# A vision tower on one core: loops written out, carried values kept in buffers used by turns, the first pair's row sums begun one stage earlier

## The chip, the cores and the metric

The kernel runs on 1 core of one Trainium2 chip. The metric is the device time of one execution in microseconds (us). Engines are called as the profile calls them: PE (matmuls), PEld (its weight loads), DVE (VectorE), ACT (ScalarE), POOL (GpSimd), SP (SyncE, which only issues transfers here).

## The reference

A two-layer transformer tower over 16 images of 64x64 pixels with 64 channels, f32. Cut to what matters:

```python
h = tok(x)                                  # 8x8 windows pooled by attention: 64 tokens of 64 channels an image
h = h + attn0(layernorm(h))                 # one-head attention with a relative bias
h = h + memory(layernorm(h))                # product-key memory, 8 heads
h = h + attn1(layernorm(h))                 # differential attention, 2 x 8 heads, gated
h = h + ffn(layernorm(h))                   # router picks 31 of 64 tokens

# memory: two times 64 keys a head, 16 best of each, the 16 best of the 256 sums
scores, idx = top_k(key scores, 16)         # for each half of the key
final, pick = top_k(scores0[:, None] + scores1[None, :], 16)
w = softmax(final)
k, v = sum(w * keys_table[ind]), sum(w * values_table[ind])   # 16 rows of 4096 for each token and head
out = causal_softmax(q @ k.T) @ v @ Wo
```

## The kernel before, in words

Two images make a pair: 128 tokens, one for each partition. The 8 pairs (p = 0 to 7) go through six parts, and each engine's program has a function for its share of each part.

- `front(p)` does tok, the first attention and the memory's queries. On DVE it begins with `qsum` (L1119, the window sums of the input) and ends with `xn_f` (L1108). On PE it begins with L545, which needs DVE's `qT`; `prob_a` is turned and summed in L570 to L596, and L600 and L601 make the tokens `h_f` (added up on DVE in L1167).
- `search(p)` finds the 16 picks of each head on DVE, and ends by writing the row numbers `idx_stage` (L1268), a bias `bias_next` and the pick weights `w_next` (L1272).
- The gather of a pair runs on POOL: it copies `idx_stage` to `idx_live` (L505), then issues 96 indirect DMAs (L521), each fetching one table row for each of the 128 tokens, in 6 chunks of 16. This covers 6 of the 8 heads. The ring `gath` holds 3 chunks. A half chunk waits for the semaphore `row_parts_free` until PE has taken the half chunk that lay there three chunks before.
- `rows(p)` is that taking (called a take here): 8 matmuls a half chunk on PE (L678) into `sums`, weighted by `w_live`, which DVE spreads from the pick weights once for three chunks (L1326). "Take 1.0" below means the first half of chunk 1.
- `dense(p)` handles the other 2 heads by scoring all 4096 rows, in 16 pieces: a score on DVE (L1346, from `dist`), an exponential on ACT (L1062), a mask and product on DVE (L1339), transposes on PE (L840), a copy on ACT (L870), products on PE (L832).
- `back(p)` does the memory's attention, the second attention, the router and the output.

Each engine's program interleaves the parts by hand. `in_turns` lets each part do one step a turn, and `paced` says how many steps a part does in each turn. The DVE program is, in short:

```python
in_turns(front(0), second()); keep(1); shift(1)
in_turns(search(0, 0))
in_turns(front(1), paced(search(0, 1), PACE))                                # stage 1
...
in_turns(front(2), paced(search(1), PACE), rows(0, ROWS_AT_0), dense(0))     # stage 2
pass_weights(2); carry(0); shift(2); keep(3)
with eng.Fori(1, pairs - 2) as i:                                            # five iterations
    in_turns(front(i + 2), dense(i), paced(search(i + 1, room=BB[2]), EVEN), back(i - 1), rows(i))
    pass_weights(i + 2); carry(i); shift(i + 2); keep(i + 3)
in_turns(search(pairs - 1), back(pairs - 3), rows(pairs - 2), dense(pairs - 2))
in_turns(back(pairs - 2), rows(pairs - 1), dense(pairs - 1))
in_turns(back(pairs - 1))
```

So while pair i+2 is in front, pair i+1 is searched for, pair i's rows are taken, and pair i-1 is in back. `Fori` is a loop of the hardware: one copy of the code, with registers for addresses and semaphore counts, and a branch back at the end of an iteration. PE and ACT have the same loop; POOL has one of 3 iterations with 2 gathers each, SP one for the loads of the input.

As one copy of the code can name only one buffer, what a pair carries along is copied on by DVE between iterations: `pass_weights` copies `w_next` to `w_mid`, `bias_next` to `dbias` and `dist_next` to `dist` (L1363 to L1365), `carry` and `shift` pass `h` and its normed transpose `xcT` through `h_mid` to `h_b` (L1378, L1379, L1370, L1371), and `keep` fills `h_next` and `xcT_next` (L1355, L1356). PE's `back` waits for the semaphore `carried_over`, DVE's `rows` for `pick_weights_passed_on`.

Of the kernel before, what the change touches and what calls it, by code (L numbers as in the profile page):

```python
# [25 lines left out]
P = 128  # L26
# [26 lines left out]
ROWS_AT_0 = (2, 4, 6, 8, 11)  # L53
# [67 lines left out]
def vit_tower_kernel(nc, a, out):  # L121
    pairs = a["xw"].shape[0] // P
    with ExitStack() as ctx:
# [65 lines left out]
        h_f = sb("h_f", [P, C])  # L189
# [17 lines left out]
        xcT = sb("xcT", [C, P])  # L207
# [21 lines left out]
        h_next = sb("h_next", [P, C])  # L229
        xcT_next = sb("xcT_next", [C, P])  # L230
        h_mid = sb("h_mid", [P, C])
        xcT_mid = sb("xcT_mid", [C, P])
        w_mid = sb("w_mid", [P, ROWS])
        idx_live = sb("idx_live", [P, 2, ROWS], U32)
        w_next = sb("w_next", [P, ROWS])

        dsim = sb("dsim", [P, 2, ND, NKEY])
        dist_next = sb("dist_next", [P, 2, ND, NKEY])
        dist = sb("dist", [P, 2, ND, NKEY])
        bias_next = sb("bias_next", [P, ND])  # L240
        dbias = sb("dbias", [P, ND])
# [10 lines left out]
        xcT_b = sb("xcT_b", [C, P])  # L252
        h_b = sb("h_b", [P, C])
# [110 lines left out]
        s_dl = sem("distances_passed_on")  # L364
# [21 lines left out]
        s_wm = sem("pick_weights_passed_on")  # L386
# [3 lines left out]
        s_rot = sem("carried_over")  # L390
        s_keep = sem("kept_for_later")
        s_shift = sem("shifted_on")
# [90 lines left out]
        def _(eng):  # L483
# [9 lines left out]
            with eng.Fori(1, pairs) as p:  # L493

                eng.wait_ge(s_ya, 2 * p)
                load_x(p)

        @block.gpsimd
        def _(eng):
# [40 lines left out]
        def _(eng):  # L540
            def front(p):
# [93 lines left out]
                for m in range(4):  # L635
                    ins = eng.matmul(FB[0][:, m * P:(m + 1) * P], w_pk[:, m * P:(m + 1) * P], xcT[:, :],
                                     start=True, stop=True)
# [65 lines left out]
            def back(p):  # L703

                eng.wait_ge(s_rot, p + 1)
                eng.nop(nofuse=True)
                for h in range(NH):
                    ins = eng.matmul(BB[1 + h // 4][0:C, h % 4 * P:(h % 4 + 1) * P], w_q2[:, h * C:(h + 1) * C],
                                     xcT_b[:, :], start=True, stop=True)
# [158 lines left out]
        def _(eng):  # L868
# [3 lines left out]
            def front(p):  # L872
# [55 lines left out]
                copy(xcT[:, :], FB[1][0:C, 0:P], s_xctc)  # L928
# [126 lines left out]
            def dense(p):  # L1055
                first = isinstance(p, int) and p == 0
                for k in range(PIECES + 2):
                    if k < PIECES:
# [3 lines left out]
                        eng.activation(dense_e[:, :], dense_s[:, k % 3, :], ACT.Exp, bias=dbias[:, k // 8:k // 8 + 1])\  # L1062
# [23 lines left out]
            in_turns(front(1), paced(search(0, 1), PACE))  # L1086
# [4 lines left out]
            in_turns(front(2), paced(search(1), PACE), rows(0, ROWS_AT_0), dense(0))  # L1091
            with eng.Fori(1, pairs - 2) as i:
# [7 lines left out]
        def _(eng):  # L1100
# [9 lines left out]
            def front(p):  # L1110
                step = Steps(eng, n_front, FRONT_STEPS, p)

# [54 lines left out]
                step(eng.tensor_tensor(h_f[:, :], FB[0][:, 0:C], bo_r[:, :], ALU.add))  # L1167

                step((yield from norm(1, xn_f[:, :], h_f[:, :])))
# [23 lines left out]
                step(eng.tensor_tensor(h_f[:, :], h_f[:, :], o1[:, :], ALU.add))  # L1193
                (yield from norm(4, xn_f[:, :], h_f[:, :])).then_inc(s_xc, 1)
                step.end()

            def search(p, part=None, room=FB[1]):
# [61 lines left out]
                if part != 0:  # L1259
                    yield from last_pick(step, ds, hot_)  # L1260
# [8 lines left out]
                if part != 0:  # L1269
                    eng.wait_ge(s_lz, p + 1)  # L1270
                    eng.tensor_tensor(bias_next[:, :], fin[:, ds, TOPK - 1], lz[:, :], ALU.subtract)
                eng.tensor_copy(w_next[:, cols], room[:, 384:512][:, cols]).then_inc(s_search, 1)  # L1272
                step.end()

            def last_pick(step, ds, room):
# [18 lines left out]
                eng.tensor_tensor(dist_next[:, :, :, :], dsim[:, :, :, :], bc(star_v[:, :, :], [NKEY], [3]), ALU.subtract)  # L1294
# [353 lines left out]
```

## Time and profile before

| | |
|---|---|
| time, median of 3 runs | 1270.8 us (1267.38 to 1271.65) |
| the profiled execution's own time | 1270.48 us |
| its span on the core | 1268.7 us |
| mean clock of PE | 0.726 of full speed |
| tail after the loop's last iteration | 954.0 to 1268.7 us |

The span is what the trace covers, and the profiled execution's time is 1.8 us longer. Busy shares in the profile are means over the whole span; an engine may be the bound in one stage and idle in another. Times in rows are counted from the start of the span. A row's number in brackets is how long its engine sat idle ahead of it, and behind the arrow stands what ended that; "issue" means that the engine waited for nothing that the profile shows.

### The profile page before, as it was taken

What the parts mean: (1) busy time and instruction counts of PE and PEld (TensorE: products, weight loads), DVE (VectorE), ACT (ScalarE), POOL (GpSimd) and SP (SyncE); (2) the same over time, 40 slices, a digit from 0 to 9 for tenths busy, and PEclk for the clock granted to TensorE, in tenths of its full rate; (3) what the DMA queues carried; (4) which work ended last, traced back from release to release, by engine and by line L of the source; (5) the groups of instructions that cost most, each with busy time, mean ns of one, the idle gap of its engine ahead of it and who ended that gap; (6) DMA issues with size and microseconds to landing.
All of it is one profiled execution on the core that took longest, in us unless ns stands there. A gap on an engine that the chain in (4) does not pass through costs nothing.

```text
span 1268.7 us, 19719 instructions
## 1 busy us (share of the span) xinstructions
PE 769.5 (61%) x6088; PEld 594.7 (47%) x6088; DVE 831.4 (66%) x3241; ACT 448.1 (35%) x1316; POOL 781.1 (62%) x781
## 2 busy tenths in 40 slices
PE   3406245686666675766657665668576763766263
PEld 2304234465455544645446534555465553545242
DVE  4386588668777778758775878768788781453024
ACT  1202113255433443433533452344434531542032
POOL 0007606777677775777576766677577777777600
PEclk9656556797787787768877777778777776776655
DMA  8302424113311151115111231111111111111100
GB/s 315 133 2 71 160 67 158 61 47 122 113 41 50 52 184 34 48 51 182 37 46 45 91 141 35 47 51 51 35 49 50 49 49 53 50 51 53 50 1 1
DMA packets 31774, 92.91 MB, mean 73 GB/s; under 512 B 13904, under 2 KB 13904, under 8 KB 28368
## 3 DMA queue, kind: packets, MB, share of 16 engines
q0 software_dynamic: 24576, 50.38, 13.9%
q1 hardware_dynamic: 4496, 35.65, 7.3%
q10 hardware_dynamic: 2624, 6.04, 1.4%
q8 instruction: 24, 0.39, 0.1%
q14 instruction: 54, 0.44, 0.1%
HBM read 91.76 MB, written 0.26 MB: 73 GB/s over the span
## 4 chain that ended last, share of the span: by engine, by line
DVE 42%; PE 26%; issue 13%; POOL 13%; ACT 3%; DMA 1%; DVEq 1%; POOLq 0%; ACTq 0%; SPq 0%
POOL gath L521 13%; DVE dense_s L1346 4%; DVE dense_s L1339 3%; PE sums L678 2%; PE front L832 2%; DVE fidx L1248 2%; PE back L721 2%; DVE topi_u L1317 2%; DVE sims L1247 2%; PE front L596 2%; DVE qsum L1119 2%; DVE sims L1245 2%; DVE sims_b L1310 2%; DVE topi_u L1309 2%; PE front L549 2%
## 5 line engine op out<-in xcount | busy, mean ns | idle before, releaser
L521 POOL DMA_INDIRECT gath<-in_table,idx_live x768 | 778.1, 1013 | 319.2 <-issue 225.5
L832 PE MATMUL front<-dense_t,table_live 128*128 128x128 f32 x1024 | 186.4, 340 | 27.3 <-ACT dense_t L870 27.0
L832 PEld LDWEIGHTS front<-dense_t,table_live 128*128 128x128 f32 x1024 | 167.2, 245 | 56.4 <-ACT dense_t L870 33.5
L1062 ACT ACTIVATE dense_e<-dense_s,dbias 128x512 f32<-128x512 f32 x128 | 92.5, 723 | 191.0 <-DVE dense_s L1346 190.4
L678 PE MATMUL sums<-gath,w_live 128*32 128x128 f32 x1536 | 79.2, 345 | 73.6 <-DMA gath<-in_table,idx_live 58.4
L870 ACT ACTIVATE dense_t<-front 128x512 f32<-128x512 f32 x128 | 75.6, 591 | 67.8 <-PE front L840 67.4
L1339 DVE SCALAR_TENSOR_TENSOR dense_s<-dense_s,dense_e 128x512 f32<-128x512 f32 x128 | 88.2, 689 | 13.3 <-ACT dense_e L1062 12.3
L840 PE MATMUL front<-packed,dense_s 128*128 128x128 f32 x512 | 94.3, 316 | 0.0
L678 PEld LDWEIGHTS sums<-gath,w_live 128*32 128x32 f32 x1536 | 47.4, 133 | 92.7 <-DMA gath<-in_table,idx_live 56.7
L1346 DVE SCALAR_TENSOR_TENSOR dense_s<-dist 128x512 f32<-128x512 f32 x128 | 87.8, 686 | 4.0 <-PE front L840 3.8
L840 PEld LDWEIGHTS front<-packed,dense_s 128*128 128x128 f32 x512 | 75.8, 169 | 1.4 <-issue 1.4
L1393 DVE TENSOR_REDUCE max<-back 128x4 f32<-128x512 f32 x16 | 11.1, 691 | 82.1 <-PE back L721 81.0
L513 POOL COPY idx_live<-idx_stage 128x64 uint32<-128x64 uint32 (+1 forms) x2 | 0.9, 464 | 91.1 <-DVE idx_stage L1268 91.1
L730 PE MATMUL back<-packed,sp 128*128 128x128 f32 x64 | 16.3, 430 | 60.8 <-DVE sp L1399 60.7
L1018 ACT ACTIVATE sp<-back,max 128x128 f32<-128x128 f32 x128 | 45.0, 392 | 18.2 <-DVE max L1416 18.1
L1119 DVE TENSOR_REDUCE qsum<-xw 128x32 f32<-128x2048 f32 x16 | 35.9, 2280 | 17.2 <-issue 13.8
L870 ACT ACTIVATE sp<-back 128x512 f32<-128x512 f32 x32 | 18.3, 596 | 79.7 <-PE back L730 44.8
L730 PEld LDWEIGHTS back<-packed,sp 128*128 128x128 f32 x64 | 11.6, 217 | 64.1 <-DVE sp L1399 63.7
L775 PE MATMUL back<-k_exp,q3T 128*128 128x512 f32 x64 | 38.6, 689 | 0.0
L780 PE MATMUL back<-packed,k_exp 128*128 128x128 f32 x64 | 16.3, 410 | 35.3 <-DVE k_exp L1425 35.3
L1416 DVE TENSOR_REDUCE max<-back 128x4 f32<-128x512 f32 x32 | 21.1, 686 | 23.5 <-PE back L775 23.5
L545 PE MATMUL front<-qT,packed 128*128 128x64 f32 x16 | 5.2, 424 | 50.7 <-DVE qT L1126 50.7
(311 smaller groups left out, 1735.9 us busy)
## 6 DMA issues: line engine op xcount, KB each, us to landing
xw<-in_xw SPq DMA_DIRECT2D x16, 1024.0 KB, 6.7
xT<-in_xT SPq DMA_DIRECT2D x8, 2048.0 KB
gath<-in_table,idx_live POOLq DMA_INDIRECT x768, 2.5
packed<-in_packed ACTq DMA_DIRECT2D x1, 1665.5 KB, 20.5
packed<-in_packed ACTq DMA_DIRECT2D x1, 1434.5 KB, 12.0
packed<-in_packed ACTq DMA_DIRECT2D x1, 490.0 KB, 6.5
out_h<-out_sb ACTq DMA_DIRECT2D x8, 32.0 KB
table_live<-in_table SPq DMA_DIRECT2D x1, 0.5 KB, 26.7
```

Source lines behind the costliest of these rows:

```text
L521: eng.indirect_dma_start(gath[:, slot(c, k), :], None, a["table"], bass.IndirectOffsetOnAxis(idx_live[:, side, t:t + 1], axis=0))\
L678: ins = eng.matmul(sums[g:g + 32, c % 4 * P:(c % 4 + 1) * P], w_live[:, lo:lo + 32], gath[:, slot(c, k), :], start=(t % 4 == 0), stop=(t % ...
L730: ins = eng.transpose(BB[1 + h // 4][:, h % 4 * P:(h % 4 + 1) * P], s2[:, h * P:(h + 1) * P], ident[:, :])
L775: eng.matmul(BB[n % 3][:, :], q3T[:, m * P:(m + 1) * P], k_exp[:, m, half * 4:half * 4 + 4, :], start=False, stop=True).then_inc(s_s3, 1)
L832: ins = eng.matmul(FB[3][:, h * P:(h + 1) * P], table_live[:, h, j + m, :], dense_t[:, m * P:(m + 1) * P], start=(j + m == 0), stop=(j + m ...
L840: ins = eng.transpose(FB[2][:, m * P:(m + 1) * P], dense_s[:, (k - 2) % 3, m * P:(m + 1) * P], ident[:, :])
L870: eng.activation(o, i, ACT.Copy, scale=scale).then_inc(s, 1)
L1018: ins = eng.activation(s3[:, h, :], BB[h // 4 % 3][:, h % 4 * P:(h % 4 + 1) * P], ACT.Exp, bias=max3[:, h:h + 1], accum_out=sum3[:, h:h + 1])
L1062: eng.activation(dense_e[:, :], dense_s[:, k % 3, :], ACT.Exp, bias=dbias[:, k // 8:k // 8 + 1])\
L1119: ins = eng.tensor_reduce(qsum[:, n * 32:(n + 1) * 32], xw[:, n * 2048:(n + 1) * 2048].rearrange("p (w x) -> p w x", w=32), AX.X, ALU.add)
L1339: eng.scalar_tensor_tensor(sk, sk, 0.0, dense_e[:, :], ALU.is_ge, ALU.mult).then_inc(s_dw, 1)
L1346: eng.scalar_tensor_tensor(dense_s[:, k % 3, :].rearrange("p (b a) -> p b a", b=EIGHT), bc(dist[:, 0, h, :], [EIGHT], [1]), SECOND_MORE, b ...
```

## The change

It does three things.

1. The loops of PE, ACT, DVE, POOL and SP are written out: a Python loop emits each iteration's instructions one after the other, with fixed addresses and counts.
2. What a pair carries along lies in buffers used by turns: four for `h` and for `xcT`, two each for pick weights, `dist` and bias. The copies `keep`, `pass_weights`, `shift` and `carry` and their five semaphores are gone. PE's `back` waits for `xcT` itself and for the output of the pair before; DVE's `rows` and `dense` wait for the search.
3. Of the takes of pair 0 (`rows(0)`), those of chunks 0 and 1 and the first spread of `w_live` are done in stage 1, the rest in stage 2; and `dense(0)` starts 5 turns later in stage 2.

```diff
-ROWS_AT_0 = (2, 4, 6, 8, 11)
+ROWS_AT_0 = (8, 15, 20, 27, 30)
+SHARE_0 = (1,) * 19
+LATER = (0,) * 5 + (1,) * 24
...
-        h_f = sb("h_f", [P, C])
+        h_of = [sb(f"h{n}", [P, C]) for n in range(4)]
...
-            with eng.Fori(0, (pairs - 2) // 2) as n:
+            for n in range((pairs - 2) // 2):
                 for u in (1, 2):
                     gather(n * 2 + u, u % 2)
                     landed(n * 2 + (u - 1))
...
             def back(p):
 
-                eng.wait_ge(s_rot, p + 1)
-                eng.nop(nofuse=True)
+                eng.wait_ge(s_xctc, p + 1)
+                if p > 0:
+                    eng.wait_ge(s_out, p)
...
-            in_turns(front(1), paced(search(0, 1), PACE))
-            in_turns(front(2), paced(search(1), PACE), rows(0, ROWS_AT_0), dense(0))
-            with eng.Fori(1, pairs - 2) as i:
+            first_rows = rows(0, ROWS_AT_0)
+            in_turns(front(1), paced(search(0, 1), PACE), paced(first_rows, SHARE_0))
+            in_turns(front(2), paced(search(1), PACE), first_rows, paced(dense(0), LATER))
+            for i in range(1, pairs - 2):
                 in_turns(front(i + 2), dense(i), paced(search(i + 1, room=BB[2]), EVEN), back(i - 1), rows(i))
...
-                eng.wait_ge(s_wm, p + 1)
                 for n in range(2):
+                    eng.wait_ge(s_search, p + 2 if p > 0 else n + 1)
...
             def dense(p):
 
+                dist = dist_of[p % 2]
+                eng.wait_ge(s_search, p + 2)
...
-            in_turns(front(1), paced(search(0, 1), PACE))
-            pass_weights(1)
...
-            keep(2)
-            in_turns(front(2), paced(search(1), PACE), rows(0, ROWS_AT_0), dense(0))
-            pass_weights(2)
-            carry(0)
-            shift(2)
-            keep(3)
-            with eng.Fori(1, pairs - 2) as i:
+            in_turns(front(2), paced(search(1), PACE), first_rows, paced(dense(0), LATER))
+            for i in range(1, pairs - 2):
                 in_turns(front(i + 2), dense(i), paced(search(i + 1, room=BB[2]), EVEN), back(i - 1), rows(i))
-                pass_weights(i + 2)
-                carry(i)
-                shift(i + 2)
-                keep(i + 3)
```

On DVE, at the end of an iteration of the loop, this stands before, behind the write of `w_next`; after the branch comes `qsum` of the next pair.

```order
L1363 COPY w_mid<-w_next 128x96
L1364 COPY dbias<-bias_next 128x2
L1365 COPY dist<-dist_next 128x256
L1378 COPY h_b<-h_mid 128x64
L1379 COPY xcT_b<-xcT_mid 64x128
L1370 COPY h_mid<-h_next 128x64
L1371 COPY xcT_mid<-xcT_next 64x128
L1355 COPY h_next<-h_f 128x64
L1356 COPY xcT_next<-xcT 64x128
L1527 REGISTER_ALU
L1527 COMPARE_AND_BRANCH
```

At the same place on DVE after the change the search's last three writes (`w` is now one of two buffers) are followed by the next pair's `qsum`.

```order
L1261 CAST idx_stage<-back 128x96
L1264 TENSOR_TENSOR bias<-fin,lz 128x2
L1265 COPY w<-back 128x96
L1112 TENSOR_REDUCE qsum<-xw 128x32 x2
L1118 TENSOR_SCALAR q_bd<-qsum 64x64 x2
```

Nine copies, a register instruction and a branch have gone from between the two parts.

On PE, in the middle of stage 2 before the change: takes (L678), dense products and transposes (L832, L840), and the steps of `front(2)` that lead to the tokens (L596, L600).

```order
L678 MATMUL sums<-gath,w_live 32x128 x8
L832 MATMUL front<-dense_t,table_live 128x128 x4
L840 MATMUL front<-packed,dense_s 128x128 x4
L596 MATMUL front<-prob_a,packed 128x512 x2
L660 MATMUL front<-packed,fidx 64x64 x2
L660 MATMUL front<-packed,fidx 32x32 x4
L660 MATMUL front<-packed,fexp 64x64 x2
L660 MATMUL front<-packed,fexp 32x32 x4
L678 MATMUL sums<-gath,w_live 32x128 x8
L832 MATMUL front<-dense_t,table_live 128x128 x4
L840 MATMUL front<-packed,dense_s 128x128 x4
L600 MATMUL front<-packed,ctx_bd 128x64
```

The same place on PE after the change; L584 is what L596 was, L648 what L660 was, L588 what L600 was, L829 the dense transposes, L666 the takes, L821 the dense products.

```order
L577 MATMUL front<-packed,qk 128x128 x8
L584 MATMUL front<-prob_a,packed 128x512 x2
L648 MATMUL front<-packed,fidx 64x64 x2
L648 MATMUL front<-packed,fidx 32x32 x4
L648 MATMUL front<-packed,fexp 64x64 x2
L648 MATMUL front<-packed,fexp 32x32 x4
L588 MATMUL front<-packed,ctx_bd 128x64
L589 MATMUL front<-packed,q_bd 128x64
L829 MATMUL front<-packed,dense_s 128x128 x4
L666 MATMUL sums<-gath,w_live 32x128 x8
L821 MATMUL front<-dense_t,table_live 128x128 x4
```

The token matmuls L588 and L589 no longer stand behind a take and a dense piece, and no dense piece stands ahead of L584.

On DVE, at the end of stage 2 after the change, behind `xn_f`, the last step of `front(2)`: L1334 is the dense mask and product, L1341 the dense score. Rows that only repeat this pair are left out; in all five pairs and one L1334 stand here, where before one L1339 stood.

```order
L1099 TENSOR_SCALAR xn_f<-h,mv_f,std_f 128x64
L1334 SCALAR_TENSOR_TENSOR dense_s<-dense_s,dense_e 128x512
L1341 SCALAR_TENSOR_TENSOR dense_s<-dist 128x512
...
L1334 SCALAR_TENSOR_TENSOR dense_s<-dense_s,dense_e 128x512
L1112 TENSOR_REDUCE qsum<-xw 128x32 x2
```

Five dense pieces have moved from ahead of the front's end to behind it.

## Rows read from the trace of the kernel before

**Rows 1.** The page, first part: busy us (share) and instructions of each engine.
```profile
PE 769.5 (61%) x6088; PEld 594.7 (47%) x6088; DVE 831.4 (66%) x3241; ACT 448.1 (35%) x1316; POOL 781.1 (62%) x781
```

**Rows 2.** The page, chain of work that ended last, by engine.
```profile
DVE 42%; PE 26%; issue 13%; POOL 13%; ACT 3%; DMA 1%; DVEq 1%; POOLq 0%; ACTq 0%; SPq 0%
```

**Rows 3.** Waits: engine and line, what it waited for, us, times, longest.
```profile
POOL gath L521 <- PE sums L678: 83.8, 12, 38.8
...
DVE qsum L1119 <- issue: 13.8, 4, 3.5
```

**Rows 4.** Timeline of DVE, end of the first iteration: start, us, instruction, idle ahead.
```profile
397.04 0.25 DVE L1272 COPY w_next<-back 128x96 f32<-128x96 f32 x1
...
398.81 0.21 DVE L1356 COPY xcT_next<-xcT 64x128 f32<-64x128 f32 x1
402.48 4.48 DVE L1119 TENSOR_REDUCE qsum<-xw 128x32 f32<-128x2048 f32 x2 [3.45 <-issue]
```

**Rows 5.** Windows, qsum to qsum: from:to, length, busy by engine, PEclk, DMA.
```profile
268.20:402.50 134.30, 94.07 (x795) 74.13 (x793) 102.63 (x401) 59.09 (x173) 98.27 (x98) 0.80 0.25 80
402.50:539.10 136.60, 92.36 (x761) 72.63 (x761) 102.50 (x400) 55.77 (x164) 97.99 (x98) 0.78 0.24 77
539.10:680.80 141.70, 94.70 (x749) 73.73 (x753) 102.84 (x400) 55.71 (x164) 98.18 (x98) 0.75 0.23 75
680.80:818.90 138.10, 93.19 (x785) 72.32 (x773) 102.57 (x400) 56.03 (x166) 96.95 (x98) 0.77 0.24 77
```

**Rows 6.** Windows of PE alone around that boundary: busy, granted clock, DMA.
```profile
399.10:402.40 3.30, 3.08 (x46) 1.00 0.16 45
402.40:407.60 5.20, 0.00 (x0) 0.76 0.21 59
407.60:418.00 10.40, 9.85 (x68) 0.63 0.19 53
```

**Rows 7.** Timeline of POOL: pair 2's gather from start to the next pair's.
```profile
398.31 0.97 POOL L521 DMA_INDIRECT gath<-in_table,idx_live  x1 [0.86 <-POOL idx_live L505]
...
479.00 0.97 POOL L521 DMA_INDIRECT gath<-in_table,idx_live  x1 [0.30 <-issue]
487.96 0.95 POOL L521 DMA_INDIRECT gath<-in_table,idx_live  x1 [7.99 <-PE sums L678]
...
531.72 0.95 POOL L521 DMA_INDIRECT gath<-in_table,idx_live  x1 [0.30 <-issue]
533.78 0.26 POOL L505 COPY idx_live<-idx_stage 128x96 uint32<-128x96 uint32 x1 [1.11 <-DVE idx_stage L1268]
```

**Rows 8.** Timeline of DVE in stage 2.
```profile
221.39 0.69 DVE L1156 TENSOR_TENSOR q_exp<-front,packed 128x512 f32<-128x512 f32 x1 [3.35 <-PE front L596]
...
234.89 0.23 DVE L1167 TENSOR_TENSOR h_f<-front,packed 128x64 f32<-128x64 f32 x1 [4.77 <-PE front L601]
...
255.06 0.69 DVE L1339 SCALAR_TENSOR_TENSOR dense_s<-dense_s,dense_e 128x512 f32<-128x512 f32 x1 [0.34 <-ACT dense_e L1062]
...
257.15 0.69 DVE L1339 SCALAR_TENSOR_TENSOR dense_s<-dense_s,dense_e 128x512 f32<-128x512 f32 x1 [0.79 <-ACT dense_e L1062]
257.75 0.69 DVE L1346 SCALAR_TENSOR_TENSOR dense_s<-dist 128x512 f32<-128x512 f32 x1
...
264.75 0.33 DVE L1108 TENSOR_SCALAR xn_f<-h_f,mv_f,std_f 128x64 f32<-128x64 f32 x1
265.62 0.69 DVE L1339 SCALAR_TENSOR_TENSOR dense_s<-dense_s,dense_e 128x512 f32<-128x512 f32 x1 [0.54 <-ACT dense_e L1062]
```

**Rows 9.** Timeline of PE in stage 2, ahead of L600.
```profile
231.41 2.08 PE L832 MATMUL front<-dense_t,table_live 128*128 128x128 f32 x8
234.14 0.50 PE L600 MATMUL front<-packed,ctx_bd 128*128 128x64 f32 x2
```

**Rows 10.** Timelines of DVE behind the loop and of PE late in the tail.
```profile
954.19 2.12 DVE L1305 MAX8 top<-sims 128x8 f32<-128x64 f32 x16 [2.10 <-ACT sims L870]
...
1203.80 1.08 PE L678 MATMUL sums<-gath,w_live 128*32 128x128 f32 x16 [8.89 <-DMA gath<-in_table,idx_live]
```

More of the change, by code:

```diff
@@ L205, in vit_tower_kernel @@
         o1 = sb("o1", [P, C])
-        xcT = sb("xcT", [C, P])
+        xcT_of = [sb(f"xcT{n}", [C, P]) for n in range(4)]
         qpkT = q_exp[:, 0:512]
@@ L227, in vit_tower_kernel @@
         idx_stage = sb("idx_stage", [P, ROWS], U32)
[L229 to L233, printed above, removed]
         idx_live = sb("idx_live", [P, 2, ROWS], U32)
-        w_next = sb("w_next", [P, ROWS])
+        w_of = [sb(f"w{n}", [P, ROWS]) for n in range(2)]
         dsim = sb("dsim", [P, 2, ND, NKEY])
[L238 to L241, printed above, removed]
+        dist_of = [sb(f"dist{n}", [P, 2, ND, NKEY]) for n in range(2)]
+        bias_of = [sb(f"bias{n}", [P, ND]) for n in range(2)]
         lz = sb("lz", [P, ND])
@@ L492, in _ @@
             load_table(eng, 0)
-            with eng.Fori(1, pairs) as p:
+            for p in range(1, pairs):
                 eng.wait_ge(s_ya, 2 * p)
@@ L1085, in _ @@
             in_turns(search(0, 0))
-            in_turns(front(1), paced(search(0, 1), PACE))
+            first_rows = rows(0, ROWS_AT_0)
+            in_turns(front(1), paced(search(0, 1), PACE), paced(first_rows, SHARE_0))
             eng.wait_ge(s_search, 2)
@@ L1166, in front @@
                 eng.wait_ge(s_tok, p + 1)
-                step(eng.tensor_tensor(h_f[:, :], FB[0][:, 0:C], bo_r[:, :], ALU.add))
-                step((yield from norm(1, xn_f[:, :], h_f[:, :])))
+                step(eng.tensor_tensor(h[:, :], FB[0][:, 0:C], bo_r[:, :], ALU.add))
+                step((yield from norm(1, xn_f[:, :], h[:, :])))
                 step((yield from norm(2, hh[:, :], xn_f[:, :])))
@@ L1192, in front @@
                 step(eng.tensor_tensor(o1[:, :], o1[:, :], ln2b[:, :], ALU.add))
[L1193 to L1194 removed]
+                step(eng.tensor_tensor(h[:, :], h[:, :], o1[:, :], ALU.add))
+                (yield from norm(4, xn_f[:, :], h[:, :])).then_inc(s_xc, 1)
                 step.end()
@@ L1504, in _ @@
             in_turns(front(0), second())
-            keep(1)
-            shift(1)
             in_turns(search(0, 0))
-            in_turns(front(1), paced(search(0, 1), PACE))
-            pass_weights(1)
+            first_rows = rows(0, ROWS_AT_0)
+            in_turns(front(1), paced(search(0, 1), PACE), paced(first_rows, SHARE_0))
             eng.tensor_copy(ident_b[:, :], ident[:, :])
@@ L1520, in _ @@
             step.end()
-            keep(2)
-            in_turns(front(2), paced(search(1), PACE), rows(0, ROWS_AT_0), dense(0))
-            pass_weights(2)
-            carry(0)
-            shift(2)
-            keep(3)
-            with eng.Fori(1, pairs - 2) as i:
+            in_turns(front(2), paced(search(1), PACE), first_rows, paced(dense(0), LATER))
+            for i in range(1, pairs - 2):
                 in_turns(front(i + 2), dense(i), paced(search(i + 1, room=BB[2]), EVEN), back(i - 1), rows(i))
-                pass_weights(i + 2)
-                carry(i)
-                shift(i + 2)
-                keep(i + 3)
             in_turns(search(pairs - 1), back(pairs - 3), rows(pairs - 2), dense(pairs - 2))
-            pass_weights(pairs)
-            carry(pairs - 2)
-            shift(pairs)
             in_turns(back(pairs - 2), rows(pairs - 1), dense(pairs - 1))
-            carry(pairs - 1)
             in_turns(back(pairs - 1))
```

66 lines of the change are left out of this document (20 added, 46 removed).

## The prediction, made before the changed kernel was run

> **What bounds the kernel now.** The page's first part comes first: no engine is busy for more than 66% of the span, DVE 831.4 us, POOL 781.1, PE 769.5 [rows 1], so the time lies in how they hand work to each other. The chain that ended last runs 42% through DVE, 26% through PE, 13% through POOL, and 13% is "issue", in which nothing that is seen was waited for [rows 2]. POOL's part of the chain is the end, where it gathers for the last pairs; in the loop DVE's program sets the pace and PE answers it.
>
> The list of waits tells two things [rows 3]. POOL stands 83.8 us for PE's takes, 38.8 of it at once (pair 0, for its first take in stage 2), so POOL has room. And of all DVE's waits on "issue" there is one that counts: `qsum`, 13.8 us in 4 times. The loop has five iterations, so four branches back. The timeline shows one: `w_next` is written at 397.04 to 397.29, the nine copies end at 399.02, and `qsum` begins at 402.48 after 3.45 us of "issue" [rows 4]. From the end of `w_next` to the next `qsum` it is 5.2 us.
>
> What is lost there is more than DVE's time. PE runs dry, and its granted clock, 1.00 just ahead of the boundary, is 0.76 over the stretch without work and 0.63 over the 10 us behind it [rows 6] (0.50 would be the 1.2 GHz level throughout, 1.00 the 2.4 GHz level). Last I read each period from `qsum` to `qsum`: 134.3, 136.6, 141.7 and 138.1 us [rows 5]. Less 5.2 the bodies are 129.1, 131.4, 136.5 and 132.9. DVE is busy 102.5 to 102.8 in each, so they differ by waits. The first, the only one without such a gap ahead of it, is the shortest and has the highest clock, 0.80.
>
> **The boundaries.** Nine copies and the branch go; `qsum` follows the search's last write. The nine take 1.7 us (397.29 to 399.02) and the idle time 3.45; both lie on DVE between two parts for which PE and POOL wait. Why would written-out code not stall too? `qsum` has four such waits in the list and no other line of DVE has one of that kind near it [rows 3], though some 760 of DVE's instructions stand outside the loop in a row. So I count 4 x 5.2 = 20.8 us.
>
> The Trainium skill ("Advanced Engine Details and Errata", Control Flow Timing) gives a compare-and-branch about 108 ns; by it a boundary would return the copies and a tenth, 1.8 us, and four of them 7 in place of 20.8. The row decides against that price, with 3.45 us. Its "Runtime: NRT & Kernel Launch", Instruction fetch mechanics, says that a taken branch out of the fetched window must wait for a fetch while code in sequence is fetched ahead; with that the row agrees.
>
> **PE's clock behind the boundary.** With `qsum` 5.2 us earlier PE no longer stands dry for that long. The three bodies behind a gap are 133.6 in the mean, 4.5 above the first; the fifth, which has a gap ahead too, I take to be like them. None of this need return (the clock may fall elsewhere: `qT` still comes only after 4.48 us of `qsum`) or all four times 4.5. I take 2 us each, a little under half, as a share of the dips is PE's own waiting later in the body: -8. A floor stands under it. POOL's own time for a pair is 398.31 to 479.97 up to where it waits for PE, 487.96 to 532.67 from there, and 1.13 for copying the numbers [rows 7]: 81.7 + 44.7 + 1.1 = 127.5. A body of 129.1 clears it by 1.6 us. The 7.99 us that POOL waits for take 1.0 in that pair is what a shorter period eats first.
>
> **Stage 1.** Four takes of pair 0 and one spread of `w_live` come in, two of `keep`'s copies go out. A take costs 1.08 us at the clock of a late row [rows 10]. PE has idle time in this stage, and two of the four stand ahead of matmuls that DVE waits for: between 0 and 4.3 us; I take 1.5 for those two, less 0.4 for the copies at 0.2 each: +1.1. The spread only moves from stage 2 to stage 1 on DVE and cancels.
>
> **Stage 2.** `dense(0)` begins five turns later, so five pieces no longer stand ahead of the tokens. On DVE a piece is two operations, 257.15 to 258.44, 1.3 us [rows 8]: 6.5 us. `q_exp` waits 3.35 us for PE at 221.39, where PE's sequence has a dense piece ahead of L596; the order shows none there afterwards: 3.35. The tokens wait 4.77 at 234.89 [rows 8] while PE does a take, 1.1, and a dense piece, 231.41 to 234.14, 2.7 [rows 9]; these 3.8 go behind L600, but DVE may be late by then, so 2 of them count. Together 11.9, and `xn_f`, whose end is 264.75 + 0.33 = 265.1, comes at 265.1 + 1.1 - 11.9 = 254.3.
>
> Then the five pieces stand bare behind it. Alone, a piece comes every 2.09 us (255.06 to 257.15); the first begins 0.5 after `xn_f` and the last ends 0.7 after it starts: 0.5 + 5 x 2.09 + 0.7 = 11.7, so DVE is done at 266.0, and `qsum` follows. Before, the stage's copies stood there and `qsum` came at 268.20 (the first window's start [rows 5]). This gives -2.2. Without the two stalls' return it is -2.2 + 5.35 = +3; if the bare pieces come at DVE's own 1.3 each and all 3.8 return, -2.2 - 4 - 1.8 = -8.
>
> **What costs nothing.** Behind the loop the copies go too, but there DVE waits 2.10 us for ACT's copy of `sims` right after them [rows 10], which hides that they are gone. If that copy were early, it would be worth 1.7 more. POOL's head start on pair 0's later chunks ends in the ring: pair 1's gather can't start before its numbers, at the end of stage 2's search, and its second half then waits for the takes of the first iteration, whose place in DVE's and PE's turns is fixed. So the 38.8 us come back as waits, and I count 0. The tail from the loop's end is kept, since POOL's gathers set it: PE's last take waits 8.89 us for its rows at 1203.80 [rows 10]. The new waits of `rows` and `dense` on DVE are for DVE's own earlier writes, at least a `qsum` of 4.48 us before; if something did hold them, dense pieces and, for `rows`, PE's takes and so POOL's ring would queue behind. PE's wait for the last output stands where `carried_over` waited for the same. SP and POOL issue the same transfers in the same order.
>
> **Sum.** Against the profiled execution, 1270.48 us, of which 1268.7 is the span and 1.8 lies around it; it is 0.3 under the median of the runs shown. 1268.7 - 2.2 - 20.8 - 8 = 1237.7, and 1.8 more: 1239.5, as 1239 us.
>
> **Rivals.** (a) PE stays at its full clock through the boundary and bodies come down to the first one's 129.1 (4 x 4.5 = 18 in place of 8) or to POOL's floor of 127.5 in all five: 1229 to 1221. For it: the first iteration; against it: PE still waits for DVE inside each body. (b) Only the boundaries return; the clock falls elsewhere, and stage 2 gives nothing: 1270.5 - 20.8 = 1250. For it speaks that stage 2's gain and the bare pieces nearly cancel. (c) The 3.45 us is not the branch's but something that stays, so that a boundary returns the 1.7 us of copies alone: 1270.5 - 4 x 1.7 - 2.2 = 1261. The Trainium skill's price for a branch, cited above, would lead here. All four stalls at the one place with a branch are against it. (d) POOL is the bound: at 533.78 it waits only 1.11 us for DVE's numbers [rows 7], so a period can shrink by no more: 1270.5 - 4 x 1.1 = 1266. Against it, its 7.99 us wait earlier in the same pair. (e) The early takes pay by themselves: if the whole 38.8 us went through to the end, 1239.5 - 38.8 = 1201. The gather of pair 1, bound to its search, is against it. (f) The other side: written-out code, five copies long on PE, ACT and DVE, runs ahead of its fetches while 25% of the DMA time is taken by loads and gathers. A fetch waited for costs about 3.45, as here; two an iteration on the path eat the 5.2 of a boundary and turn the sign, and six give 5 x 6 x 3.45 = 104 less the 31 gained: 1270.5 + 73 = 1343. Against it: the instructions ahead of the loop show none.
>
> **How the numbers follow.** Forecast 0.46, (a) 0.20, (b) 0.15, (c) 0.03, (d) 0.06, (e) 0.04, (f) 0.06. The forecast's own range, from its bounds, goes from 1270.5 - 8 - 20.8 - 18 = 1224 to 1270.5 + 3 - 20.8 = 1253. To hold 8 in 10 the range takes in (a) and (b), 1220 to 1255, and leaves out (c) to (f), 0.19. About 0.3%, 3.8 us, is what a measurement of this kernel can tell from no change; half of (d) lies within it, so faster has 0.46 + 0.20 + 0.15 + 0.03 + 0.03 + 0.04 = 0.91, the same 0.03, slower 0.06.
>
> **What the changed profile would show.** `qsum` within 0.5 us of the search's last write in every iteration, and no `qsum` wait on "issue"; periods near 131 us, with PE's clock above 0.9 in the first 10 us of each; POOL's wait for take 1.0 shrunk to 3 us or less; in stage 2 tokens near 224 and five bare pieces behind `xn_f`; `qsum` of the first iteration near 266; the tail still about 315 us. The forecast is wrong if waits on "issue" turn up inside the written-out code, if POOL's wait for `idx_stage` goes to nothing while periods stay above 133, or if the bare pieces take 3 us each because PE's clock is down.

## The result, and the profile after

The changed kernel takes 1236.1 us (median of 4 runs, 1230.6 to 1242.7) against 1269.9 before: the ratio is 0.974, with a 95% interval from 0.969 to 0.979. Beside the second set of experiments it was run again, 1235.9 us (1234.1 to 1238.8). The forecast was 1239, with 1220 to 1255 as the range. The profiled execution has 1233.3 us, and its span of 1231.4 is 37.3 shorter than before.

The page of the changed kernel, first part and chain:

```profile
PE 747.3 (61%) x6088; PEld 577.4 (47%) x6088; DVE 817.4 (66%) x3169; ACT 447.5 (36%) x1316; POOL 786.1 (64%) x781
...
DVE 44%; PE 26%; POOL 15%; issue 9%; ACT 4%; DMA 1%; DVEq 0%; ACTq 0%; POOLq 0%; SPq 0%
```

Busy shares are within 2 points of what they were [rows 1], and so are those of the chain [rows 2], apart from "issue", 13% before and 9% now. DVE lost only 14 us of work; the other 23 us of the span were waits.

The timeline of DVE at the end of the first iteration, which answers to [rows 4]:

```profile
390.79 0.25 DVE L1265 COPY w<-back 128x96 f32<-128x96 f32 x1
390.95 2.28 DVE L1112 TENSOR_REDUCE qsum<-xw 128x32 f32<-128x2048 f32 x1
```

`qsum` starts as the search's last write ends. The list of DVE's waits has no `qsum` wait on "issue" any more, and its largest wait on "issue" at any line is 0.3 us.

Windows from `qsum` to `qsum`, the columns of [rows 5], and below them PE alone around the first boundary, the columns of [rows 6]:

```profile
263.87:391.00 127.13, 85.17 (x731) 67.22 (x732) 100.60 (x393) 54.22 (x161) 73.07 (x71) 0.83 0.22 71
391.00:522.10 131.10, 89.89 (x767) 70.23 (x766) 100.77 (x392) 55.69 (x165) 98.96 (x97) 0.79 0.26 82
522.10:653.40 131.30, 90.23 (x757) 70.87 (x756) 100.81 (x393) 55.14 (x164) 100.24 (x97) 0.78 0.26 81
653.40:784.80 131.40, 90.38 (x769) 70.68 (x768) 100.86 (x392) 55.79 (x166) 99.22 (x97) 0.79 0.26 81
...
391.00:396.50 5.50, 5.50 (x65) 1.00 0.17 48
396.50:406.00 9.50, 8.18 (x81) 1.00 0.20 51
```

Four periods make 521 us where they made 551. PE still has matmuls to do while DVE sums the windows, and its granted clock behind the boundary is 1.00, where it was 0.63 [rows 6]. Some of this is given back: over the next 10 us (406 to 416) the clock is 0.66, where it was 0.83 at the same distance from `qsum` before, and the means of the periods behind a boundary, 0.75 to 0.78 before [rows 5], are only 0.78 to 0.79.

POOL's timeline, with the waits that are left in the loop, and in the list its waits for PE's takes:

```profile
POOL gath L509 <- PE sums L666: 36.7, 15, 21.6
...
228.44 0.97 POOL L509 DMA_INDIRECT gath<-in_table,idx_live  x1 [0.80 <-POOL idx_live L493]
...
315.63 0.94 POOL L509 DMA_INDIRECT gath<-in_table,idx_live  x1 [21.57 <-PE sums L666]
...
346.35 0.94 POOL L509 DMA_INDIRECT gath<-in_table,idx_live  x1 [10.59 <-PE sums L666]
...
522.24 0.26 POOL L493 COPY idx_live<-idx_stage 128x96 uint32<-128x96 uint32 x1 [2.48 <-DVE idx_stage L1261]
```

The 83.8 us [rows 3] are 36.7. The wait of 7.99 us in the middle of pair 2's gather [rows 7] is gone; that gather now runs through. Pair 1's gather starts at 228.4 instead of 263.9 and then loses 32 us in the ring.

The end of stage 2 on DVE, which answers to [rows 8]: the tokens, the front's last step, some of the bare pieces, and `qsum`.

```profile
222.33 0.23 DVE L1160 TENSOR_TENSOR h<-front,packed 128x64 f32<-128x64 f32 x1 [1.43 <-PE front L589]
...
250.28 0.31 DVE L1099 TENSOR_SCALAR xn_f<-h,mv_f,std_f 128x64 f32<-128x64 f32 x1
251.15 0.69 DVE L1334 SCALAR_TENSOR_TENSOR dense_s<-dense_s,dense_e 128x512 f32<-128x512 f32 x1 [0.57 <-ACT dense_e L1052]
...
259.10 0.69 DVE L1334 SCALAR_TENSOR_TENSOR dense_s<-dense_s,dense_e 128x512 f32<-128x512 f32 x1 [2.12 <-ACT dense_e L1052]
...
263.26 0.69 DVE L1334 SCALAR_TENSOR_TENSOR dense_s<-dense_s,dense_e 128x512 f32<-128x512 f32 x1 [0.79 <-ACT dense_e L1052]
263.87 4.47 DVE L1112 TENSOR_REDUCE qsum<-xw 128x32 f32<-128x2048 f32 x2
```

The tokens come at 222.3 instead of 234.9, five bare pieces take from 251.15 to 263.95, and the loop starts 4.3 us earlier. The span's 37.3 us, by stage: 4.3 up to the loop, 32.7 from the first `qsum` in the loop to the fifth search's last write (682.2 to 649.5), and 0.3 behind it.

One remark on all profiles below: the start-up before pair 1's `qsum` takes from 91.4 to 95.3 us, also among kernels whose instructions up to there are the same (91.9 in the changed kernel, 95.3 with its third part undone). Stages are therefore compared by their lengths and not by when they end.

### The profile page after: what moved, and what is told of

The parts are those of the page before. It is cut to its first block, busy times and chain, and to the rows that moved or that the text cites. A ratio compares the mean times of both kernels' runs of the same rounds, so it can differ in the third digit from the quotient of the medians.

```text
span 1231.4 us, 18486 instructions
## 1 busy us (share of the span) xinstructions
PE 747.3 (61%) x6088; PEld 577.4 (47%) x6088; DVE 817.4 (66%) x3169; ACT 447.5 (36%) x1316; POOL 786.1 (64%) x781
## 4 chain that ended last, share of the span: by engine, by line
DVE 44%; PE 26%; POOL 15%; issue 9%; ACT 4%; DMA 1%; DVEq 0%; ACTq 0%; POOLq 0%; SPq 0%
POOL gath L509 15%; DVE dense_s L1341 3%; PE front L821 3%; DVE dense_s L1334 3%; DVE fidx L1241 2%; DVE sims L1240 2%; PE back L710 2%; DVE topi_u L1310 2%; PE sums L666 2%; DVE sims L1238 2%; DVE topi_u L1302 2%; PE front L584 2%; DVE sims_b L1303 2%; DVE qsum L1112 2%; PE front L551 2%
## 5 line engine op out<-in xcount | busy, mean ns | idle before, releaser
L821 PE MATMUL front<-dense_t,table_live 128*128 128x128 f32 x1024 | 180.2, 332 | 34.4 <-ACT dense_t L860 34.1
L821 PEld LDWEIGHTS front<-dense_t,table_live 128*128 128x128 f32 x1024 | 160.5, 237 | 61.9 <-ACT dense_t L860 36.4
L1052 ACT ACTIVATE dense_e<-dense_s,bias 128x512 f32<-128x512 f32 x128 | 92.4, 722 | 133.1 <-DVE dense_s L1341 132.9
L666 PE MATMUL sums<-gath,w_live 128*32 128x128 f32 x1536 | 74.9, 330 | 62.6 <-DMA gath<-in_table,idx_live 56.7
L1334 DVE SCALAR_TENSOR_TENSOR dense_s<-dense_s,dense_e 128x512 f32<-128x512 f32 x128 | 87.1, 680 | 18.4 <-ACT dense_e L1052 17.8
L829 PE MATMUL front<-packed,dense_s 128*128 128x128 f32 x512 | 93.8, 315 | 0.0
L1341 DVE SCALAR_TENSOR_TENSOR dense_s<-dist 128x512 f32<-128x512 f32 x128 | 87.7, 685 | 4.8 <-PE front L829 4.6
L666 PEld LDWEIGHTS sums<-gath,w_live 128*32 128x32 f32 x1536 | 44.8, 128 | 80.0 <-DMA gath<-in_table,idx_live 53.6
L829 PEld LDWEIGHTS front<-packed,dense_s 128*128 128x128 f32 x512 | 74.9, 167 | 1.1 <-issue 1.1
L719 PE MATMUL back<-packed,sp 128*128 128x128 f32 x64 | 16.3, 431 | 60.7 <-DVE sp L1366 60.6
L860 ACT ACTIVATE qk<-front 128x512 f32<-128x512 f32 x32 | 19.1, 597 | 58.5 <-PE front L537 48.7
```

The costliest lines, as they stand in the source:

```text
L666: ins = eng.matmul(sums[g:g + 32, c % 4 * P:(c % 4 + 1) * P], w_live[:, lo:lo + 32], gath[:, slot(c, k), :], start=(t % 4 == 0), stop=(t % ...
L719: ins = eng.transpose(BB[1 + h // 4][:, h % 4 * P:(h % 4 + 1) * P], s2[:, h * P:(h + 1) * P], ident[:, :])
L821: ins = eng.matmul(FB[3][:, h * P:(h + 1) * P], table_live[:, h, j + m, :], dense_t[:, m * P:(m + 1) * P], start=(j + m == 0), stop=(j + m ...
L829: ins = eng.transpose(FB[2][:, m * P:(m + 1) * P], dense_s[:, (k - 2) % 3, m * P:(m + 1) * P], ident[:, :])
L860: eng.activation(o, i, ACT.Copy, scale=scale).then_inc(s, 1)
L1334: eng.scalar_tensor_tensor(sk, sk, 0.0, dense_e[:, :], ALU.is_ge, ALU.mult).then_inc(s_dw, 1)
```

## Experiments

### Loops written out, and nothing else

```diff
-            with eng.Fori(1, pairs - 2) as i:
+            for i in range(1, pairs - 2):
```

The same for POOL's and SP's loops; the copies and the first sums stay as before.

> The kernel before with its loops written out and nothing else: the nine copies stay, the first sums stay in stage 2. If the 3.45 us ahead of qsum are the branch's: each of the four boundaries shrinks from 5.2 to 1.8 us, -13.8, and PE is dry for less long, some -5 of the 8 counted for the clock: near 1251 us, with no qsum wait on issue. If the stall belongs to something else at that place: 1270, the wait still there. If POOL bounds the period: -4.4, near 1266. If written-out code stalls for fetches: above 1270, with waits on issue inside the iterations.

Measured: 1259.6 us (1255.0 to 1265.2), ratio 0.990 (0.987 to 0.993). Its DVE at the end of the first iteration, its PE behind two boundaries, and three periods:

```profile
402.49 0.21 DVE L1356 COPY xcT_next<-xcT 64x128 f32<-64x128 f32 x1
402.73 4.48 DVE L1119 TENSOR_REDUCE qsum<-xw 128x32 f32<-128x2048 f32 x2
...
402.70:408.20 5.50, 3.72 (x49) 1.00 0.17 48
408.20:417.70 9.50, 8.97 (x64) 0.64 0.19 50
538.70:544.20 5.50, 4.04 (x52) 1.00 0.19 48
544.20:553.70 9.50, 8.93 (x75) 0.82 0.19 50
...
402.73:538.71 135.98, 94.29 (x760) 72.97 (x759) 102.73 (x400) 55.90 (x164) 98.25 (x98) 0.75 0.25 78
538.71:672.10 133.39, 93.58 (x764) 73.43 (x763) 102.47 (x400) 55.67 (x164) 97.81 (x98) 0.76 0.26 80
672.10:808.60 136.50, 94.85 (x763) 73.63 (x762) 102.94 (x400) 55.89 (x164) 98.78 (x98) 0.75 0.25 78
```

The stall is gone with the branch, at all four boundaries. That the stall is the branch waiting for code is not shown by itself; the run shows that it comes and goes with the loops. The Trainium skill's price for a compare-and-branch (page "Advanced Engine Details and Errata", Control Flow Timing, about 108 ns) would have left most of it in place. The Trainium skill's page "Runtime: NRT & Kernel Launch", Instruction fetch mechanics, has a taken branch wait for its target's code if that is not at hand; the row agrees. But the time fell by 10, not by the 19 that I expected; by the ratio's interval it is 9 to 16, which leaves out 19 and not 13.8. From the loop's first `qsum` to its last write the trace shows 672.3 against 682.1: there the 13.8 us of stalls went and 4 came back inside the iterations, in one execution, and the slowest of the six. The nine copies alone leave PE dry for 1.5 to 1.8 us of the first 5.5, and its clock behind the boundary is 0.64 to 0.82: better than 0.61, nowhere near 1.00.

### A pause in the changed kernel, bare and with PE kept busy

The first kernel puts two sums of a constant ahead of `qsum` at the four boundaries of the changed kernel:

```diff
+                if i < pairs - 3:
+                    eng.tensor_reduce(pad[:, 0:32], packed[:, 0:2048]...)
+                    eng.tensor_reduce(pad[:, 32:96], packed[:, 0:1024]...)
```

> The changed kernel with two extra sums of a constant on DVE ahead of qsum at each of the four boundaries, 2.28 + 1.22 = 3.5 us, the length of the stall that went. If the boundary's price is its length alone: +14 us, periods 134.7. If PE's running dry costs on top, through its clock: granted clock behind the boundary down from 1.00 to 0.7 or less, periods 137 to 138, +24 us.

The second has the same pause and on PE, ahead of qT's matmul:

```diff
                 eng.wait_ge(s_simc, 2 * p)
+                if 4 <= p:
+                    for _ in range(4):
+                        eng.matmul(FB[0][:, :], ident[:, :], packed[:, 0:512], start=True, stop=True)
                 eng.wait_ge(s_mean, p + 1)
```

> The same pause, and PE does four idle matmuls of 128x128 by 128x512 into a free bank while it waits for qT, some 3.4 us. If the clock is what costs on top of the length: the clock behind the boundary stays near 1.00 and periods are 134.7 to 135.5, +14 to +17 us against the changed kernel. If something else costs it: like the unfilled pause.

Measured: 1260.5 us (1255.6 to 1265.4) with the bare pause, 1253.6 (1251.3 to 1259.2) with PE kept busy, against 1235.9 for the changed kernel beside them. The bare pause, on PE, its clock, and one period:

```profile
407.81 0.41 PE L534 MATMUL front<-qT,packed 128*128 128x64 f32 x2 [3.04 <-DVE qT L1120]
...
402.40:407.90 5.50, 2.46 (x44) 1.00 0.16 48
407.90:417.40 9.50, 9.00 (x65) 0.64 0.18 50
...
402.40:538.80 136.40, 94.68 (x763) 74.64 (x762) 104.32 (x394) 55.76 (x165) 98.69 (x98) 0.76 0.25 78
```

The same with the idle matmuls (L535), which run while `qT` is awaited:

```profile
399.59 3.70 PE L535 MATMUL front<-packed 128*128 128x512 f32 x8
403.13 0.33 PE L537 MATMUL front<-qT,packed 128*128 128x64 f32 x2
...
397.40:402.90 5.50, 5.50 (x50) 1.00 0.18 48
402.90:412.40 9.50, 8.17 (x77) 1.00 0.20 50
...
397.40:531.60 134.20, 93.23 (x774) 71.76 (x773) 104.12 (x394) 55.96 (x166) 99.77 (x98) 0.80 0.26 80
```

A pause of 3.3 us costs 24.6 us in four when PE runs dry for 3 us of each, and 17.7 when PE works through it. The 7 us between them come from the idle matmuls alone, and the traces show where: over the 9.5 us behind the boundary the granted clock is 0.64 or 1.00, and the four bodies behind a pause are 133.2 us each or 129.8 to 131.8, 8.8 apart in sum. Length and clock are thus priced apart: four times 3.3 is 13.3, and what PE's drought adds is some 7. The filled pause's own excess of 4 over its length is not accounted for.

### The copies, with PE kept busy

The first experiment's kernel, with two of those idle matmuls at each boundary, for the 1.8 us of copies:

```diff
+                if 4 <= p:
+                    for _ in range(2):
+                        eng.matmul(FB[0][:, :], ident[:, :], packed[:, 0:512], start=True, stop=True)
```

> The kernel before with its loops written out (the copies stay, 1259.6 us) and two idle matmuls on PE, 1.7 us, ahead of qT's matmul at each of the four boundaries, as long as the copies keep qT back. If the copies' price beyond their 1.8 us is PE's clock: the clock behind the boundary goes from 0.64 to 1.00, periods from 136 to 133, and the time to 1252. If it is not the clock: 1260.

Measured: 1249.7 us (1247.9 to 1256.8), 10 less than without them, by adding work.

```profile
401.00:406.50 5.50, 5.50 (x54) 1.00 0.18 48
406.50:416.00 9.50, 8.18 (x78) 1.00 0.19 50
```

So of the 16 us by which the changed kernel without its third part (below) beats the written-out loops, some 7 are the copies' length on DVE, four times 1.7, and most of the rest is what they do to PE's clock.

### The loop of before, with PE kept busy

```diff
+                if not isinstance(p, int):
+                    for _ in range(6):
+                        eng.matmul(FB[0][:, :], ident[:, :], packed[:, 0:512], start=True, stop=True)
```

> The kernel before, loops and copies kept, with six idle matmuls on PE, 5.2 us, ahead of qT's matmul in each of the five iterations. If a good part of the boundary's price is PE's clock: +5 in the first iteration, which has no gap to fill, and 2 to 4.5 less in each of the four others, 1257 to 1267 us, clock behind the boundaries 1.00 in place of 0.5 to 0.6. If it is the length alone: 1275.

Measured: 1272.1 us (1266.3 to 1278.0), ratio 0.999 (0.996 to 1.001): a miss.

```profile
272.40:415.50 143.10, 102.29 (x803) 79.27 (x805) 102.76 (x401) 59.17 (x173) 98.58 (x98) 0.79 0.24 75
415.50:550.20 134.70, 93.84 (x786) 71.31 (x779) 102.67 (x401) 55.51 (x165) 97.39 (x98) 0.81 0.25 78
550.20:688.10 137.90, 96.86 (x753) 74.20 (x755) 102.69 (x400) 55.19 (x163) 97.33 (x98) 0.78 0.24 77
688.10:823.20 135.10, 94.27 (x806) 71.80 (x795) 102.57 (x401) 55.99 (x166) 97.80 (x98) 0.81 0.25 78
```

The three periods behind a gap are shorter by 1.9, 3.8 and 3.0 us than before [rows 5], 8.7 together, as the clock's part was expected to be; the fifth body, behind a gap too, is longer by 1.6 (133.0 against 131.4). The first, which has no gap for the idle matmuls to fill, is longer by 8.8, where I had counted 5. Together they cancel. It points to the clock's price in the old kernel and is no way to save it.

### The third part undone, and its halves

Three kernels from the changed one: the third part undone, the delay of `dense(0)` alone undone, the early takes alone undone; and one with a delay of 3 turns. Where the early takes are undone, `ROWS_AT_0` has its old turns again.

```diff
-            in_turns(front(1), paced(search(0, 1), PACE), paced(first_rows, SHARE_0))
-            in_turns(front(2), paced(search(1), PACE), first_rows, paced(dense(0), LATER))
+            in_turns(front(1), paced(search(0, 1), PACE))
+            in_turns(front(2), paced(search(1), PACE), first_rows, dense(0))
```

> The changed kernel with its third part undone: pair 0's takes and spreads all in stage 2 at the old turns, dense(0) from the stage's first turn. If the third part is worth what the two traces show up to the first iteration's start, 268.2 against 263.9: +4.3, near 1240 us, and the first iteration's body stays near 127. If POOL's head start pays further on as well: POOL waits at once again in stage 2, pair 1's gather begins 35 us later, the first iteration is longer by more than 2 us, and the time is 1243 or above. If the third part is worth nothing: 1236.

> The changed kernel with dense(0) begun at stage 2's first turn again, the early takes kept. By the terms of the prediction the delay gives 6.5 us of pieces and 3.35 of a wait ahead of the tokens, and pays 10.5 for the bare pieces behind the front: worth nothing, so 1236 us, first iteration from 263 to 265. Rival: the delay is what gained the 4.3 us of the traces: 1240, first iteration from 268. Other rival: the bare pieces cost more than they give: 1232, first iteration near 260.

> The changed kernel with the takes of pair 0 and their spreads back in stage 2, the delay of dense(0) kept. If the takes' place is what gained 4.3 us up to the first iteration: 1240 us, first iteration from 268. If the delay gained it: 1236, from 264. If both only work together: 1240 here and with the delay undone.

> The changed kernel with dense(0) delayed by 3 turns of stage 2 in place of 5. With no delay the early takes gave nothing (1242.6), with 5 they gave 7 us. If what counts is pieces ahead of the tokens against bare pieces behind the front: between the two, 1237 to 1240, with three bare pieces and the first iteration from 264 to 266. If two bare pieces less is the better trade: 1232 to 1234.

| | median us (lowest to highest) | stage 2 | front's end in it | bare pieces | first iteration |
|---|---|---|---|---|---|
| third part undone | 1243.4 (1242.2 to 1246.6) | 102.9 | 101.7 | 1.2 | 128.5 |
| early takes, no delay | 1242.6 (1241.1 to 1246.1) | 100.0 | 98.8 | 1.2 | 132.5 |
| delay, no early takes | 1243.2 (1239.2 to 1244.8) | 100.5 | 87.2 | 13.3 | 130.7 |
| both, delay of 3 turns | 1242.4 (1239.3 to 1245.0) | 103.6 | 94.6 | 9.0 | 130.6 |
| both, 5 turns (the change) | 1235.9 (1234.1 to 1238.8) | 98.7 | 85.4 | 13.3 | 127.1 |

The stage's columns are lengths from the profiles: from the stage's `qsum` to the loop's, to the end of the second `xn_f`, between these two, and the first iteration from `qsum` to `qsum`. The rows behind the third line (delay, no early takes) and the fourth (delay of 3) are these, the front's last step and the loop's first `qsum`:

```profile
252.80 0.31 DVE L1099 TENSOR_SCALAR xn_f<-h,mv_f,std_f 128x64 f32<-128x64 f32 x1
...
266.39 4.47 DVE L1112 TENSOR_REDUCE qsum<-xw 128x32 f32<-128x2048 f32 x2
```

```profile
260.45 0.31 DVE L1099 TENSOR_SCALAR xn_f<-h,mv_f,std_f 128x64 f32<-128x64 f32 x1
...
269.82 4.47 DVE L1112 TENSOR_REDUCE qsum<-xw 128x32 f32<-128x2048 f32 x2
```

Lines one to three were measured beside each other, lines four and five in two other sets, where the kernel before took 1273.6 and 1272.8 us instead of 1269.9. As ratios to it the lines are 0.979, 0.977, 0.977, 0.976 and 0.972, each give or take 0.003 to 0.004.

The third part is worth 7.5 us, and by the medians only as a whole: either half alone gives 1 us or less, and three turns of delay with the early takes give 1 (by the interval of its ratio it may be more). Of my expectations the one that the halves only work together held. That the delay undone costs nothing (1236) fell at 1242.6, and three turns came out above the 1237 to 1240 expected.

The table shows how the trade goes. A delay of three turns brings the front's end forward by 4 us and costs 8 in bare pieces; the next two bring it forward by 9 and cost 4. On DVE the waits of `q_exp` and of the tokens for PE tell why: 7.9 us in sum with no delay, 6.0 with three turns, 1.4 with five. So the delay pays once it passes a point in the front; which row of PE's order makes that point was not tried.

In stage 2 itself the halves nearly add up: its length falls by 2.9 with the takes alone, by 2.4 with the delay alone and by 4.2 with both. What takes the halves' gain away lies behind it, in the first iteration: 132.5 and 130.7 with one half, against 128.5 with neither and 127.1 with both. It is not ordered by when POOL starts on pair 1 (267.3, 242.6, 261.4 and 228.4 us in lines one, two, three and five), so POOL's head start alone does not explain it. It goes with PE's granted clock over the last 40 us of that iteration, 0.79, 0.62, 0.73, 0.70 and 0.79 in lines one to five, and with DVE's wait for PE ahead of `q3T` there: 2.6, 5.4, 4.1, 4.2 and 2.6 us. What sets that clock was not found, and part of it may be chance: in the two pause kernels, whose code up to the end of that iteration is the changed kernel's, it is 127.4 and 130.5 up to the pause. Of the 7.5 us the traces place 3.9 ahead of the loop (175.9 us for stages 1 and 2 against 172.0) and 1.4 in the first iteration; the rest has no place that they show.

### Idle matmuls inside the iteration

If the clock is worth this much at the boundary, it may be so at other waits of PE. The changed kernel got three idle matmuls ahead of the transposes of `o` and two ahead of the second transpose of `xn_b`, in iterations 1 to 4 and then in the fifth too.

```diff
+                if p < 4:
+                    for _ in range(3):
+                        eng.matmul(BB[1][:, :], ident[:, :], packed[:, 0:512], start=True, stop=True)
                 eng.wait_ge(s_o3g, p + 1)
```

> The changed kernel with five such idle matmuls at two other places of iterations 1 to 4 where PE waits, three ahead of the transposes of o (wait of 6.2 us) and two ahead of the second transpose of xn_b (2.7 us). If PE's clock late in the iteration (0.67 to 0.74) is what keeps periods at 131 where POOL would allow 127.5: clock above 0.8 there, periods 128 to 129, -8 us. If POOL or DVE's own work keeps them there: no change. If the idle matmuls only delay the work behind them: 133 or more, +8 us.

> The kernel with five idle matmuls in the body (1234.7 us), now in the fifth iteration too, whose body was 132.8 there against 129.6 to 130.5 in those that had them. If the idle matmuls are what made those shorter: fifth body near 130, 1231.5 us. If not: 1235.

Measured: 1234.7 us (1233.7 to 1237.4), and with the fifth 1232.4 (1230.9 to 1234.5), ratio 0.969 (0.965 to 0.972) to the kernel before. That is 3.4 us under the changed kernel, though the two intervals of the ratios overlap. Three periods of the last one, and POOL's pick-up of the row numbers at the ends of the second and the third:

```profile
392.90:523.30 130.40, 93.92 (x775) 71.48 (x774) 101.25 (x392) 55.54 (x165) 98.82 (x98) 0.80 0.27 83
523.30:652.90 129.60, 93.17 (x773) 71.05 (x772) 101.08 (x392) 55.60 (x164) 99.70 (x97) 0.80 0.27 82
652.90:782.60 129.70, 93.43 (x773) 71.16 (x773) 101.01 (x393) 55.58 (x164) 99.94 (x98) 0.80 0.27 82
...
523.44 0.26 POOL L493 COPY idx_live<-idx_stage 128x96 uint32<-128x96 uint32 x1 [1.80 <-DVE idx_stage L1267]
...
653.11 0.27 POOL L493 COPY idx_live<-idx_stage 128x96 uint32<-128x96 uint32 x1
```

The first pick-up still waits 1.80 us for DVE, the later ones not at all: at 129.6 us POOL's gather goes through without a break, and DVE or PE, made faster, would find it still busy there. The floor of 127.5 that I had added up from an earlier trace was thus 2 us too low for this execution. I had expected 8 us from the first of these kernels and 1231.5 from the second; the first was a miss, as most of its way to 128 was closed by POOL.

### The changed kernel once more

> The changed kernel itself, beside the three below on the same chip. Its four times so far lie from 1230.6 to 1242.7 us, wider than those of its variants (1239.2 to 1246.6 over all three). If the third part is worth the 7 us of the medians: near 1236 again. If it is worth what the start of the first iteration shows, about 4: 1239. If nothing: 1243.

1235.9 us: the third part's 7 us are not an accident of four runs. The profile of this run has the fifth body at 133.6 us where the first profile has 128.6, and one period of 129.3 among those of 131.4. Single periods move by 2 to 5 us between executions, and PE's clock late in the iteration moves with them. These are PE's windows over the last 40 us of the bodies of the first, second and fifth iteration, which take 127.4, 131.5 and 133.6 us:

```profile
351.49:391.49 40.00, 24.58 (x204) 0.79 0.17 48
482.89:522.89 40.00, 25.97 (x201) 0.70 0.17 48
877.15:917.15 40.00, 28.46 (x196) 0.62 0.17 46
```

Over the ten bodies of the two profiles, those with 0.79 take 127.2 to 128.6 us, those with 0.70 take 129.4 to 131.5, and those with 0.62 take 131.3 to 133.6. No run here tests which of the two, clock or length, follows the other.

## Why the prediction was right or wrong, point by point

- **The boundaries' length, -20.8.** Right: stall and copies are gone and nothing came in their place. Written-out code on DVE never stalled, so the rival on the other side is out. (736 of DVE's instructions stand ahead of the loop, not 760; the argument is the same.)
- **The stall alone** was expected, in the first experiment, to bring part of the clock along. It did not: without the copies' removal the time fell by 10, no more than the stalls' own 13.8. PE's clock is lost to the copies' 1.8 us almost as to the whole 5.2.
- **PE's clock, -8.** Sound in mechanism, and in size as far as the spread lets one say: bare against filled pause 7 us, the copies with and without idle matmuls 10, the old loop's three periods 8.7 or, with its fifth body, 7. In the changed kernel the four bodies behind a boundary sum to 522.7 us (526.0 in the second profile) against 532.4 before, so 6 to 10 came. Another 2 came in the first body, 129.1 to 127.2, which has no boundary ahead of it and for which I had counted nothing. The fifth body, which I took to be like the other three (133.6), was 131.4 in the trace before. Of the rival with bodies at POOL's floor only the first iteration came true.
- **Stage 1, +1.1.** 72.3 became 73.3, but the same stage without the early takes took 73.0 and 70.9 in two other kernels, so single traces do not carry a term of this size.
- **Stage 2, -3.3 on top of that.** It is -5.8, and two sizes that were off pull against each other: the front's end came forward by 16.0, not 11.9, and the bare pieces took 13.3 with their lead, not 11.7, at 2.4 us a piece. Of the 16.0, DVE's own work ahead of that end gave 7.1 (6.5 counted), the wait of `q_exp` 3.35 as counted, and the wait of the tokens 3.3 (4.77 to 1.43), where I had let "2 of them count"; the last 2 us are waits that I had not priced. The larger miss is outside the stage. I put the third part's effect on the first iteration at nothing, and the traces with one half of it have that iteration longer by 4.0 and 2.2 us, with both halves shorter by 1.4.
- **What costs nothing.** The tail is 318.0 us after the fifth search where it was 318.3. POOL's head start of 35 us went into 32 us of ring waits, and pair 2's gather starts as soon as its numbers are there. So the 0 held by one of its two reasons: the ring took the gain back, but pair 1's gather was not bound to the end of stage 2, as its numbers came at 226.8, 37 us ahead of that. POOL's wait for take 1.0, 5 to 9 us in each iteration before, is gone from the second iteration on; in the first, where I had expected 3 or less, it is 10.6, part of those 32.
- **The sum.** The parts by medians, from 1269.9: loops written out -10.2, copies and buffers -16.3, third part -7.5 and to the changed kernel's 1235.9. I had -28.8 for the first two together, where 26.5 came, and -2.2 for the third. Two misses of 2 and 5 us against each other made the total look closer than its parts; that much of its closeness is luck.

## What to carry to other kernels

Where two engines hand work to each other, a stall on one has two prices: its length, and what the other engine's clock does once it has run dry; a look at PE's granted clock in the 10 us behind each gap shows the second, which here added 7 us to the 13 of a bare pause, and 10 to the 7 of the copies. Test the two apart with idle matmuls into a free bank before believing either. And two reorderings that each do nothing can pay together, so price an order with both in place, and follow it into the stage behind: here, in the traces, each half gained over 2 us in stage 2 and lost about as much or more in the iteration behind it.

## What the runs showed of the hardware

At a branch back DVE stood 3.3 to 3.5 us on "issue" each time, with a body of some 400 instructions (3.1 to 3.6 in the loop with idle matmuls), while straight code of over 3000 instructions on the same engine never stood there for more than 0.3 us; the instruction queues in the page of the profile carried 0.83 MB before and 1.17 after. PE's granted clock in the stretch from 5.5 to 15 us behind a boundary's `qsum` was 0.50 to 0.61 after a drought of 5 us, 0.64 after one of 3 us, 0.64 to 0.82 after 1.5 to 1.8 us, and 1.00 where PE had worked on, be it on idle matmuls: added work made a kernel 10 us faster.
